# The row search moved to ScalarE by signs, one-hot rows two units ahead, small work between units

**Profiler page.** How to read it: one execution, slowest core, us unless ns; L and a number is a source line. 1 busy time by engine, 2 the same in 40 slices (tenths; PEclk the granted TensorE clock), 3 DMA queues, 4 the chain that set the end, 5 groups by cost and what they waited for, 6 DMA issues and landing times. The chain is left out here.

```text
span 1325.3 us, 30028 instructions
## 1 busy us (share of the span) xinstructions
PE 1097.0 (83%) x9676; PEld 712.6 (54%) x9677; DVE 787.3 (59%) x1369; ACT 514.9 (39%) x1144; POOL 244.5 (18%) x180
## 2 busy tenths in 40 slices
PE   2567788677287999999999996559999999999974
PEld 1567788676164666666666663223444444444432
DVE  5666787554597999999999963602222222223321
ACT  1000014242186888888888871501111112221111
POOL 5400006422448232222230002200000000000000
PEclk9888899898578999999999997879999999999976
DMA  8974669770036366665555568969587777777400
GB/s 244 251 250 148 207 223 318 295 237 14 26 107 202 111 204 207 207 204 177 177 177 170 173 212 267 343 180 296 183 243 239 239 237 239 237 237 240 97 14 12
DMA packets 221444, 259.77 MB, mean 196 GB/s; under 512 B 13105, under 2 KB 184580, under 8 KB 221263
## 3 DMA queue, kind: packets, MB, share of 16 engines
q1 hardware_dynamic: 124160, 155.80, 37.5%
q10 hardware_dynamic: 92540, 88.53, 20.5%
q0 software_dynamic: 4688, 14.70, 3.3%
HBM read 169.00 MB, written 90.00 MB: 195 GB/s over the span
## 5 line engine op out<-in xcount | busy, mean ns | idle before, releaser
L896 ACT CAST adj_all<-win_p 128x392 f32 x784 | 347.1, 498 | 43.9 <-PE win_p L946 22.8
L946 PEld LDWEIGHTS win_p<-adj_all,st 128*128 128x128 f16 x3136 | 214.3, 100 | 140.1 <-ACT adj_all L896 25.2
L946 PE MATMUL win_p<-adj_all,st 128*128 128x98 f16 x3136 | 257.0, 212 | 16.2 <-ACT adj_all L896 13.5
L665 PE MATMUL agg_p<-ahot,arows 128*64 128x64 f32 x3240 | 211.7, 232 | 63.8 <-DVE ahot L402 42.9
L844 DVE TENSOR_TENSOR st<-iota_lo,code 128x2048 f16 x196 | 243.5, 1242 | 30.2 <-PE win_p L946 16.0
L1496 PE MATMUL dense_p_b<-adj_all,g_hi 128*128 128x512 f16 (+1 forms) x637 | 232.1, 371 | 19.2 <-SPq L1247 16.5
L665 PEld LDWEIGHTS agg_p<-ahot,arows 128*64 128x64 f32 x3240 | 207.8, 147 | 68.7 <-issue 68.4
L961 PE MATMUL dense_p<-adj_all,g_hi 128*128 128x448 f16 x686 | 241.6, 352 | 1.1 <-DVE total L855 0.7
L961 PE MATMUL dense_p<-adj_all,g_lo 128*128 128x448 f16 x686 | 242.1, 353 | 0.0
L1496 PE MATMUL dense_p_b<-adj_all,g_lo 128*128 128x512 f16 (+1 forms) x637 | 231.9, 371 | 0.0
L844 DVE TENSOR_TENSOR adj_all<-iota_mv,code 128x1568 f16 x196 | 191.7, 978 | 0.0
(11 more groups left out here) (184 smaller groups left out, 847.2 us busy)
## 6 DMA issues: line engine op xcount, KB each, us to landing
adj_d<-adj_all ACTq DMA_DIRECT2D x14, 5488.0 KB, 19.5
adj_all<-adj_d SPq DMA_DIRECT2D x11, 6272.0 KB, 23.5
arows<-in_edge_attr_dram SPq DMA_DIRECT2D x45, 960.0 KB, 5.3
adj_all<-adj_d SPq DMA_DIRECT2D x7, 896.0 KB, 9.8
disb<-dis_d SPq DMA_DIRECT2D x24, 256.0 KB, 4.8
arows<-in_edge_attr_dram SPq DMA_DIRECT2D x9, 640.0 KB, 5.4
hT_d<-hT ACTq DMA_DIRECT2D x12, 256.0 KB
cur<-hT_d SPq DMA_DIRECT2D x12, 256.0 KB, 6.8
```

Of the source, the lines that this page charges most:

```text
L665: ins = nc.tensor.matmul(agg_p[0:EF, k % AS, q * EF:(q + 1) * EF], arows[:, k, q, c, :], hot[:, k % AS, e:e + EF], start=(c == 0), stop=(c ...
L896: nc.scalar.copy(adj[:, bass.ds(b % 2, 1), :, bass.ds(j * GN + k * WN, WN)] .rearrange("p b h d -> p (b h) d"), win_p[:, k % 4, 0:WP * MV] ...
L946: ins = nc.tensor.matmul(win_p[:, k % 4, 0:WP * MV] .rearrange("p (h c t) -> p h c t", c=WP, t=PN)[:, :, c, :], st[:, odd, k // UW, pair, ...
```

**Timings so far.**

| what | us |
|---|---|
| median of 3 runs (lowest, highest) | 1337.35 (1335.5, 1339.84) |
| the profiled execution, its own time | 1327.02 |
| its span | 1325.3 |
| TensorE busy, whole span | 1097.0 (83%) |
| VectorE busy, whole span | 787.3 (59%) |
| ScalarE busy, whole span | 514.9 (39%) |
| GpSimd busy, whole span | 244.5 (18%) |

**Computes.**

```python
h = jnp.maximum(_layernorm(x, axis=-1), 0.0)                      # x: 6250 x 128
deg = jax.ops.segment_sum(jnp.ones_like(dst, dtype=x.dtype), dst, num_segments=N)
dis = jax.lax.rsqrt(jnp.maximum(deg, 1.0))
norm = dis[src] * dis[dst]
h = jax.nn.relu(_gcn(h, W1, b1, src, dst, norm))                  # W1: 128 x 128
h = jax.nn.relu(_gcn(h, W2, b2, src, dst, norm))
...
agg = jax.ops.segment_sum(edge_attr, col, num_segments=x.shape[0])  # edge_attr: 206250 x 64
h = jnp.concatenate([x, agg, u[batch]], axis=1)
h = leaky_relu(h @ w1 + b1)
h = leaky_relu(h @ w2 + b2)
return h @ w3 + b3
```

**Patch.** The counts of the search and the counts within gathered rows go from VectorE to ScalarE, as sums of signs against a node's number less one half; the loads of nodes and edges are issued between its batches. The one-hot rows are built two units ahead instead of one. Statistics, codes, degrees and the other small pieces stand one each after a unit, from the third turn on, earlier than before, and the transposes of TensorE with them. GpSimd issues the trip of the first edges through memory and back, and that of the scales. The diff, cut to its core (the pieces for m of 7 to 10, 13 to 15 and 18 hold what stood between the units before; the last of them also takes the square of W1):

```diff
-TA, TB_, TC = 3, 5, 7
+TA, TB_, TC_, TC = 2, 3, 6, 7
 RB = 3
 GB = 5
...
                 pool.wait_ge(s_dis, 1)
                 nc.gpsimd.tensor_scalar(sdis[:, :], dis[:, :], SC1, 0.0, ALU.mult, ALU.add).then_inc(s_sdis, 1)
+                pool.wait_ge(s_firstT, 1)
+                pool.dma_start(first_d.rearrange("(p c) -> p c", p=HI), firstT[:, :]).then_inc(s_first_d, 16)
+                pool.wait_ge(s_first_d, 16)
+                pool.dma_start(startT[:, :], first_d.rearrange("(k p) -> k p", k=FETCHES)).then_inc(s_startT, 16)
+                pool.wait_ge(s_disT, 1)
+                pool.dma_start(dis_d.rearrange("(p c) -> p c", p=HI), disT[:, :]).then_inc(s_first_d, 16)
...
                 def unit(i, k):
-                    if k + 1 < AU:
-                        make_hot(0, i, k + 1)
+                    if k + 2 < AU:
+                        make_hot(0, i, k + 2)
                     else:
-                        make_hot(0, i + 1, 0)
+                        make_hot(0, i + 1, k + 2 - AU)
                     add_unit(0, i, k)
...
                 nc.vector.memset(h[:, HI - 1, :], 0.0).then_inc(s_pad, 1)
                 dve.sem_inc(s_moved, AS * AQ)
...
-                ch.link(nc.vector.tensor_copy(heads_b[:, :], heads_p[:, 0:NSR]))
-                dve.wait_ge(s_targets, 2)
-                count_rows(0)
+                nc.vector.tensor_copy(heads_b[:, :], heads_p[:, 0:NSR]).then_inc(s_heads_b, 1)
+                dve.wait_ge(s_targets, 3)
+                nc.vector.tensor_scalar(tgt[:, :], tgt[:, :], -0.5, None, ALU.add).then_inc(s_heads_b, 1)
                 dve.wait_ge(s_small_p, 2)
                 dve.wait_ge(s_const, 8)
                 ch.link(nc.vector.tensor_reduce(mx[:, 1:2], last_p[:, :], AX.X, ALU.max))
...
                 ch.link(nc.vector.memset(relT[0:OVER // AC, 1, :], FAR))
                 dve.wait_ge(s_base, 32)
                 make_hot(0, 0, 0)
+                make_hot(0, 0, 1)
                 with dve.Fori(0, TA) as i:
...
+                    for k in range(AU):
+                        unit(i, k)
+                dve.wait_ge(s_x, 80)
+                for m in range((TURNS - 1 - TA) * AU - 2):
                     unit(TA + m // AU, m % AU)
                     if m < HI // SB:
                         for k in range(m * SB, (m + 1) * SB):
                             ch.step(nc.vector.bn_stats(stats[:, k, :], h[:, k, :]))
...
+                    elif m == 11:
+                        dve.wait_ge(s_recounted, HI)
+                        ch.link(nc.vector.tensor_scalar(cnt2[:, :], sign2[:, :], 0.5, SR / 2.0, ALU.mult, ALU.add))
+                        nc.vector.scalar_tensor_tensor(out=cnt[:, 0:HI], in0=cnt[:, 0:HI], scalar=float(SR),
+                                                       in1=cnt2[:, :], op0=ALU.mult, op1=ALU.add).then_inc(s_first, 1)
...
+                    elif m == 17:
+                        dve.wait_ge(s_small_p, 7)
+                        nc.vector.tensor_copy(disT[:, :], disT_p[:, :]).then_inc(s_disT, 1)
+                    elif m == 18:
...
+                    elif m == 20:
+                        dve.wait_ge(s_small_p, 9)
+                        ch.link(nc.vector.tensor_copy(pstart[:, :], start_p[:, :]))
+                add_unit(0, TC, AU - 2)
+                add_unit(0, TC, AU - 1)
                 rounds = attr_rounds(dve)
                 with dve.Fori(0, rounds) as r:
                     start = first_turn(dve, r)
                     with dve.Fori(start, TURNS) as i:
                         make_hot(r, i, 0)
+                        make_hot(r, i, 1)
                         for k in range(AU):
...
+                            if k + 2 < AU:
+                                make_hot(r, i, k + 2)
                             add_unit(r, i, k)
                     nc.vector.tensor_scalar(iota_w[:, :], iota_w[:, :], float(AW), None, ALU.add).then_inc(s_turn, 1)
...
+                def load_nodes_part(a, b):
+                    act.dma_start(h[:, a:b, :], x[a * P:b * P, :].rearrange("(c p) f -> p c f", p=P)).then_inc(s_x, 16)
+                def count_rows(b):
+                    if b:
+                        act.wait_ge(s_counted, b * SB)
+                    if b > 3:
+                        act.wait_ge(s_recounted, (b - 3) * SB)
+                    for k in range(b * SB, (b + 1) * SB):
+                        nc.scalar.activation(cmp[:, k % SB, :], heads_b[:, :], ACT.Sign, bias=tgt[:, k:k + 1], scale=-1.0,
+                                             accum_out=sign[:, k:k + 1]).then_inc(s_counted, 1)
+                    act.wait_ge(s_counted, (b + 1) * SB)
+                    ks = slice(b * SB, (b + 1) * SB)
+                    nc.scalar.activation(row_i[:, ks], sign[:, ks], ACT.Relu, bias=half[:, :], scale=0.5
+                                         ).then_inc(s_rows_i, 1)
+                    nc.scalar.activation(cnt[:, ks], sign[:, ks], ACT.Relu, bias=half[:, :], scale=0.5
+                                         ).then_inc(s_row_f, 1)
+                def recount_rows(b):
+                    act.wait_ge(s_rows[b], 16 * SB)
+                    act.wait_ge(s_counted, min(b + 4, HI // SB) * SB)
+                    if b:
+                        act.wait_ge(s_recounted, b * SB)
+                    for k in range(b * SB, (b + 1) * SB):
+                        nc.scalar.activation(cmp[:, k % SB, 0:SR], rows[:, k % (RB * SB), :], ACT.Sign,
+                                             bias=tgt[:, k:k + 1], scale=-1.0, accum_out=sign2[:, k:k + 1]
+                                             ).then_inc(s_recounted, 1)
                 act.wait_ge(s_adst, 64)
                 act.wait_ge(s_heads, 16)
                 act.wait_ge(s_pad, 1)
-                load_nodes(act, h, s_x)
                 act.dma_start(W1_sb[:, :], W1).then_inc(s_w, 16)
                 with nc.allow_non_contiguous_dma(reason="a bias, one element per partition"):
                     act.dma_start(b1_sb[:, :], b1.rearrange("(p a) -> p a", a=1)).then_inc(s_w, 16)
...
                     nc.scalar.copy(relT[:, t:AT:2, c:c + n].rearrange("p q c -> p c q"),
                                    agg_p[:, f % 2, 0:n * AH].rearrange("p (c q) -> p c q", q=AH)
                                    ).then_inc(s_akept, 1)
-                act.wait_ge(s_arel, 2)
-                act.wait_ge(s_heads_p, -(-NSR // 512))
-                act.dma_start(dst_i[:, :], dst.rearrange("(p c) -> p c", p=EPR)).then_inc(s_edges, 16)
-                act.dma_start(src_i[:, :], src.rearrange("(p c) -> p c", p=EPR)).then_inc(s_edges, 16)
+                act.wait_ge(s_heads_b, 2)
+                for b in range(HI // SB):
+                    count_rows(b)
+                    if b < 4:
+                        load_nodes_part(b * 12, b * 12 + 12)
+                    if b == 3:
+                        act.dma_start(h[0:TAIL, HI - 1, :], x[(HI - 1) * P:N, :]).then_inc(s_x, 16)
+                        act.wait_ge(s_arel, 2)
+                        act.wait_ge(s_heads_p, -(-NSR // 512))
+                        act.dma_start(dst_i[:, :], dst.rearrange("(p c) -> p c", p=EPR)).then_inc(s_edges, 16)
+                        act.dma_start(src_i[:, :], src.rearrange("(p c) -> p c", p=EPR)).then_inc(s_edges, 16)
+                    if b >= 3:
+                        recount_rows(b - 3)
+                for b in range(HI // SB - 3, HI // SB):
+                    recount_rows(b)
                 act.wait_ge(s_var, 1)
                 nc.scalar.activation(root[:, :], var[:, :], ACT.Sqrt).then_inc(s_root, 1)
...
                         keep(i - 1)
-                    if i == len(BATCH) // 2:
+                    if i == 4:
+                        act.wait_ge(s_var, 2)
+                        nc.scalar.activation(droot[:, :], deg[:, :], ACT.Sqrt).then_inc(s_root, 1)
+                    if i == 2:
...
                         act.dma_start(ql_d[E:EP, :].rearrange("(p c) t -> p (c t)", p=P), qlpad[:, :]
                                       ).then_inc(s_stored, 16)
                 keep(len(BATCH) - 1)
-                act.wait_ge(s_var, 2)
-                nc.scalar.activation(droot[:, :], deg[:, :], ACT.Sqrt).then_inc(s_root, 1)
-                act.wait_ge(s_norm_p, 1)
-                nc.scalar.activation(norm[:, :], norm_p[:, :], ACT.Sqrt).then_inc(s_norm, 1)
-                act.wait_ge(s_firstT, 1)
-                act.dma_start(first_d.rearrange("(p c) -> p c", p=HI), firstT[:, :]).then_inc(s_first_d, 16)
...
                 act.wait_ge(s_stored, 32)
                 act.wait_ge(s_sdis, 1)
-                scale(0)
-                scale(1)
-                act.wait_ge(s_first_d, 16)
-                act.dma_start(startT[:, :], first_d.rearrange("(k p) -> k p", k=FETCHES)).then_inc(s_startT, 16)
-                act.wait_ge(s_disT, 1)
-                act.dma_start(dis_d.rearrange("(p c) -> p c", p=HI), disT[:, :]).then_inc(s_stored, 16)
```

(121 more changed lines are left out.)

**Effect.** The kernel now needs 3.2% less time.

| | before | after |
|---|---|---|
| median, us (lowest to highest, 4 runs each) | 1338.59 (1335.5 to 1344.88) | 1297.35 (1287.25 to 1305.6) |
| ratio, 95% interval | | 0.9683 (0.9599 to 0.9766) |
| the profiled execution, its own time | 1327.02 | 1301.42 |
| its span | 1325.3 | 1299.7 |

The kernel is 41.2 us faster by the medians. The two profiled executions differ by only 25.6 us, because that of before was 8.5 us faster than the fastest timed one. What follows reads mechanisms from the traces and the sizes of the parts from the timed runs.

The account below looks back on a forecast made before the run. The first stage was held back by TensorE idling some 70 us, 55 of them caused by VectorE; 55 - 13 = 42 us saved, the stage ending near 283 us and the kernel at 1295 us, between 1279 and 1317.

Parts of the forecast that it names:

- second unit ahead: In the first stage's sums: building one-hot rows two units ahead widens VectorE's slack from about 1.5 to about 5 us.
- most of the 55 us of TensorE's waits on VectorE would go: In the first stage: taking 63 us of counts and recounts off VectorE removes most of the 55 us it causes.
- The work on ScalarE: First stage: 0.8 us a count, 0.6 a recount, about 70 us in all, ready by 120 us, off the path.
- the path to a slower kernel: Unit 23, near 140 us, waits for late counts or early gathers, ScalarE's normalizing behind; ends near 1345 us; slower 0.04.
- The 13 us left for the contention of the loads and gathers and for the last turn's fill: First stage: 13 us of TensorE waiting stays, as gathers come early, attributes are wanted faster, and the last turn fills.
- The start: First stage: the sums run from about 33 us on; no gain from an earlier start was counted.
- The gathers were said to have stood still until late before: First stage: row gathers stood still until late before and now all come early, beside DMA engines already 0.94 busy.
- the 283 forecast: End of the first stage: from about 325 us to near 283 us; what follows should only shift.
- its gain of 42 us: Whole first stage: 55 us of TensorE's waits on VectorE less 13 us that stays gives 42 us.

**Why the prediction came out right in total, and where its steps missed.**

The main cause of the gain is that the counts and recounts of the search left VectorE. In the kernel before, TensorE's sums waited 42.9 us for one-hot rows and 12.0 us for the adds, both VectorE's work. Of these 54.9 us, 3.1 stood ahead of the first sum and 6.3 at the start of the last turn. The other 45.4 came between, most of them behind counts or recounts: five times TensorE stood for 5.8 to 6.2 us behind a batch of counts. After the change those 45.4 us were gone. Put back on VectorE with all else of the change kept, the counts took the kernel from 1297.35 to 1326.25 us: 29 of the 41 us. The kernel with the counts back is still 14 us faster than the one before. That is what the new order of the loads, the second unit ahead and the earlier places of the small pieces are worth together there; the places were not run alone.

Step by step:

- The forecast that most of the 55 us of TensorE's waits on VectorE would go held: 47 us went.
- The second unit ahead was held to widen VectorE's slack and to be part of this. In the old kernel it does, 17.5 us by itself. In the new one, going back to one unit ahead measured 1298.21 us, no difference that can be told. The pieces left on VectorE are short enough for one unit's slack.
- The work on ScalarE was put at 0.8 us a count and 0.6 a recount, 70 us in all, and off the path. That held: 0.80 and 0.55 us from one pass to the next, 68 us for all passes. The last recount ended at 103 us, and VectorE asked for it, after unit 23 of the 54, at 173 us. So the path to a slower kernel, TensorE waiting there for late counts, did not occur: no such wait is in the trace.
- The 13 us left for the contention of the loads and gathers and for the last turn's fill are the step that failed most. The fill took 4.7 us, which leaves 8 for contention. The wait of 8.7 us for a load of attributes did not grow, it vanished. But 38.0 us of gaps came, in which TensorE ran mostly one to four matmul entries and then stood for 0.25 to 2.5 us, nearly always within a unit. The profiled execution of before showed none. In the changed kernel they lie between 28.8 and 99.4 us, beside the gathers of rows by GpSimd (24.9 to 97.4 us), and nowhere later. With the gathers held until six units were summed, there were none before 53 us and 25.0 us of them up to 123 us, and the time stayed at 1298.92 us.
- The start was not in the sum at all; the sums were said to run from about 33 us on. Before, they ran from 31.0: ScalarE issued the node loads ahead of its copies of the turned destinations and was held by its issues until 23.4 us. The change puts them behind, and the first sum begins at 20.9 us. Done alone in the old kernel this order brought it to 23.6 us and was worth 8.2 us of the whole; the remaining 2.7 us are a batch of counts that no longer stands ahead of it. With the node loads issued first again in the new kernel, the time rose by 28 us, since five issues in place of two, with those of the weights behind them, held ScalarE until 33.8 us, and counts, gathers and first sum all slipped with it.
- The gathers were said to have stood still until late before. In fact 21 of the 49 ran by 70 us then and 28 between 203 and 249 us. The 28 ran beside sums and without a gap, so gathers alone do not make the gaps either.

The Trainium skill, in "DMA: Bandwidth & Descriptors", section "Issuing engines are not separate DMA queues", says of spreading issues over engines that it "will only save the time on the sequencer it takes to initiate the DMA, which is usually small relative to the DMA itself". The run with the node loads first shows a case where it was not small: the issue behind the first four loads of nodes, for the last 53 KB of them, lasted 12.1 us, and it lay on the path.

From the two profiled executions the stage's balance is this: the waits on VectorE behind the first sum 47.1 us shorter, the wait for attributes 8.7 shorter, the start 10.1 earlier, against 38.0 us of gaps and sums 6.3 us longer in busy time. That makes 21.6 us; smaller waits between the sums (2.3 and 0.7 us) went too, and the stage ended 24.9 us earlier, at 300.8 us in place of the 283 forecast.

That the total still came to 1297.35 us beside a forecast of 1295 was luck. The forecast set its gain of 42 us against the median, but read it from a profiled execution that took 1327.0 us where the median is 1338.6. Between the profiled executions the kernel gained 25.6 us, between the medians 41.2. That the timed executions of before had gaps that the profiled one lacked would fit. The old kernel with one small change each (two units ahead; node loads later) showed 16.0 and 18.1 us of gaps. That is an inference; no run shows it of the kernel before itself.

What stays open is what makes the gaps. Full DMA engines alone do not (a share of 1.07 ahead of the held gathers, no gap), nor do the counts on ScalarE, nor gathers alone, nor the order of the node loads (gaps of 38.0 and 42.8 us either way). That they need the gathers is shown only by where they lie. Leaving the gathers out was not tried, since the later stages' trip counts hang on their data.

**What to carry to other kernels.**

Where one engine builds what another consumes, look at how long a piece of other work between two builds is: a second buffer ahead and taking the work away cure the same wait, and their gains do not add. Read the issues of DMAs on a compute engine as time of that engine, above all at the head of its program, before its first needed result. And when freeing an engine lets a stream of gathers start early, look for what slows down beside it. Before you set a gain read from one profiled execution against a median, compare that execution's own time with the median.

**What was not expected of the hardware.**

- TensorE can stand inside a run of matmuls without any wait in the program: from 33 to 100 us in the changed kernel it was busy 29.8 of 67 us, the granted clock fell to means of 0.69 and 0.55 (between its levels of 1.2 and 2.4 GHz) after it had idled, and in the 33 us behind the last gather it was busy throughout at 0.95. In the six kernels of the experiments too these gaps, 16 to 43 us a run, lie in stretches with gathers, but for a single one of 0.2 us.
- A DMA issue on ScalarE lasted from 0.29 us (805.7 KB, the kernel before at 27.67 us) to 12.10 us (53 KB, behind four loads of nodes, in the kernel with these first) and 21.91 us (the same 53 KB in the old kernel with the node loads later, where ScalarE held up nothing by it). So its size did not set it; what was issued just ahead of it seems to, which is read from where the long ones stand and was not varied by itself.
- The read of an accumulated sum on ScalarE (0.19 us) overlaps the pass before it: the counts follow each other every 0.80 us, each 0.80 us long.
